# Dynamic convolution as matrices on one core: the engines' loops in another sequence, other first loads, and the gate product on GpSimd

### What does this kernel compute?

```
L0 attention (the stage of this change), H = 16 heads of d = 8, K = 31 taps:
  avg    = cumsum(x, axis=1) / (1, 2, ... L)
  ci     = avg by heads
  pc     = ci @ W_pe + b_pe              # 2K columns: dyn, gate
  energy = stt_energy + sigmoid(gate) * dyn
  w      = softmax(energy over the K taps), 0 before the first step
  out[t] = sum over k of w[t, k] * ci[t + k - (K - 1)]
  v      = out @ W_fc.T + residual; v = norm(v) * gamma + beta
L0 feed-forward: FP4-quantized weights and activations, silu(gate) * up, down
L1 attention: qkv, two test-time training steps with Newton-Schulz, output
L1 feed-forward: mixture of 8 experts, top 2, with capacity
```

### What does the change do?

It makes these edits:

- **Orders.** The four order lines are gone, each engine's loop calls its steps directly. TensorE: `turn`, the last two convolutions of the batch before, two energy products, convolution 0, the first two energy products of the batch after, `project`, convolution 1. VectorE: the bands of a batch are turned between the energies of the next, with band 0 already at the end of the turn before, as are `energy_rows` and `row_maximum` of group 0. ScalarE and GpSimd are woven likewise; `x_beta(b)` stands ahead of `normal_weights(b + 1, 1)` now. The quantization pieces come in the turns b = 3 to 7.
- **The gate product.** VectorE's `gated` is removed. ScalarE copies the dyn energies with their bias to a new buffer `dy` (`dynamic`), and GpSimd multiplies `dy` and `sg`. TensorE's next product into a bank waits for both copies and no longer for the product.
- **First loads.** W_pe comes in one transfer and not 16; the b_gate and W_fc transfers are issued by ScalarE and not by SyncE. W_fc's transpose is made in the turn b = 0.
- **Small things.** VectorE's memset of `ci_diag` goes to GpSimd, ahead of the weights, with that of `padded`. The inverse root of tiles 8 to 31 is made by a pow on GpSimd in place of ScalarE's square root and VectorE's reciprocal.

The core of the diff:

```diff
-            v.reciprocal(t0, root).then_inc(ln["step"].sem, ln["step"].unit)
+            if r:
+                base -= 1
+                t0 = root
+            else:
+                v.reciprocal(t0, root).then_inc(ln["step"].sem, ln["step"].unit)
...
+            pool.memset(ci_diag.rearrange("p s g i j d -> p (s g i j d)"), 0.0).then_inc(conv_zero.sem, conv_zero.unit)
+            pool.memset(padded, 0.0).then_inc(conv_zero.sem, conv_zero.unit)
...
+            def gated(b, g):
...
+                pool.wait_ge(sig_ready.sem, sig_ready.at(n + 1))
+                pool.wait_ge(dyn_ready.sem, dyn_ready.at(n + 1))
+                if n >= 2:
+                    pool.wait_ge(energy_ready.sem, energy_ready.at(n - 1))
+                pool.tensor_tensor(out=pr[0:GP, g % 2, :], in0=dy[0:GP, g % 2, :], in1=sg[0:GP, g % 2, :], op=ALU.mult).then_inc(prod_ready.sem, prod_ready.unit)
...
             for b in range(-1, NB):
...
+                normal_weights(b, 1)
+                less_maximum(b, 3)
+                normal_weights(b, 2)
+                normal_weights(b, 3)
+                gated(b + 1, 0)
+                gated(b + 1, 1)
+                average(b + 2)
+                gated(b + 1, 2)
+                less_maximum(b + 1, 0)
+                gated(b + 1, 3)
+                if b == -1:
...
+                    pool.tensor_tensor(out=std[:, FIRST_TILES:], in0=ve[:, FIRST_TILES:], in1=minus_half[:, 0:1].to_broadcast([P, NT - FIRST_TILES]), op=ALU.pow).then_inc(ln["std"].sem, ln["std"].unit)
+                less_maximum(b + 1, 1)
+                normal_weights(b + 1, 0)
+                less_maximum(b + 1, 2)
+                x_beta(b)
...
-            for h in range(H):
-                act.dma_start(w_pe[h * HD:(h + 1) * HD, :], L0_attn_W_pe).then_inc(first_in.sem, first_in.unit)
+            by_head = bass.AP(L0_attn_W_pe.tensor, L0_attn_W_pe.offset, [[0, H], [2 * K, HD], [1, 2 * K]])
+            act.dma_start(w_pe[:], by_head).then_inc(first_in.sem, first_in.unit)
+            act.wait_ge(zeroed.sem, zeroed.at(3))
+            for j in range(HG):
+                act.dma_start(b_gate[j * KP:j * KP + K, :], L0_attn_b_pe[K:2 * K].unsqueeze(1)).then_inc(first_in.sem, first_in.unit)
+            act.dma_start(w_fc[:], L0_attn_W_fc).then_inc(first_in.sem, first_in.unit)
...
+            def dynamic(b, g):
...
+                nc.scalar.activation(dy[0:GP, g % 2, :], bank[DYN[g % 2]][0:GP, :], ACT.Identity, bias=b_dyn[0:GP, :]).then_inc(dyn_ready.sem, dyn_ready.unit)
...
             normalised(1)
-            layernorm_root(act, 1, FIRST_TILES, NT)
...
+            dynamic(0, 0)
             for b in range(-1, NB):
...
+                gate(b + 1, 0)
+                gate(b + 1, 1)
+                dynamic(b + 1, 1)
+                conv_turned(b - 1)
...
+                energy(b + 1, 0)
+                gate(b + 1, 2)
+                dynamic(b + 1, 2)
+                energy(b + 1, 1)
+                gate(b + 1, 3)
+                dynamic(b + 1, 3)
+                energy(b + 1, 2)
+                exponentials(b + 1, 0)
+                energy(b + 1, 3)
+                exponentials(b + 1, 1)
+                normalised(b + 3)
+                diagonal(b + 1)
+                exponentials(b + 1, 2)
+                exponentials(b + 1, 3)
+                dynamic(b + 2, 0)
...
                 if n >= 2:
-                    pe.wait_ge(prod_ready.sem, prod_ready.at(n - 1))
+                    pe.wait_ge(sig_ready.sem, sig_ready.at(n - 1))
+                    pe.wait_ge(dyn_ready.sem, dyn_ready.at(n - 1))
...
+            pe.wait_ge(made2.sem, made2.at(5))
+            energy_parts(0, 0)
+            energy_parts(0, 1)
             turn(1)
...
             for b in range(-1, NB):
...
+                if b >= 0:
+                    turn(b + 2)
+                convolve(b - 1, 2)
+                convolve(b - 1, 3)
+                energy_parts(b + 1, 2)
+                energy_parts(b + 1, 3)
+                convolve(b, 0)
+                energy_parts(b + 2, 0)
+                energy_parts(b + 2, 1)
...
+                project(b - 1)
+                convolve(b, 1)
...
-            nc.vector.memset(ci_diag.rearrange("p s g i j d -> p (s g i j d)"), 0.0).then_inc(diag_zero.sem, diag_zero.unit)
...
             for b in range(-1, NB):
...
+                energy_rows(b + 1, 1)
+                turn_band(b, 1)
+                row_maximum(b + 1, 1)
+                energy_rows(b + 1, 2)
+                weight_sums(b + 1, 0)
+                energy_rows(b + 1, 3)
+                row_maximum(b + 1, 2)
...
+                weight_sums(b + 1, 1)
+                row_maximum(b + 1, 3)
+                turn_band(b, 2)
+                turn_band(b, 3)
+                weight_sums(b + 1, 2)
+                weight_sums(b + 1, 3)
+                if b >= 3:
+                    weight_levels(dve, b - 3)
+                scan(b + 3)
...
+                residual(b - 1)
+                turn_band(b + 1, 0)
+                energy_rows(b + 2, 0)
+                rows_of_ci(b + 2)
+                row_maximum(b + 2, 0)
```

185 lines of the change are left out of this document (87 added, 98 removed).

### What did one profiled run look like?

How to read it: one execution, slowest core, us unless ns; L and a number is a source line. 1 busy time by engine, 2 the same in 40 slices (tenths; PEclk the granted TensorE clock), 3 DMA queues, 4 the chain that set the end, 5 groups by cost and what they waited for, 6 DMA issues and landing times.

```text
span 1298.3 us, 16860 instructions
## 1 busy us (share of the span) xinstructions
PE 1022.7 (79%) x5265; PEld 663.9 (51%) x5265; DVE 854.5 (66%) x1960; ACT 483.0 (37%) x958; POOL 413.7 (32%) x350
## 2 busy tenths in 40 slices
PE   3477766368577679999998999999988871889991
PEld 1255545334574445555556555555646541666761
DVE  7678897787996867777775777777646662423320
ACT  2655664564355632222223222222332220445451
POOL 4344454343552350000000000000005656377776
PEclk9778888779898899999999999999999995899996
DMA  2556546100000320000630000000001213656432
GB/s 76 173 183 195 170 130 209 52 0 1 1 1 1 139 92 21 20 21 16 240 127 1 17 17 24 16 24 0 17 17 42 86 51 109 139 102 137 78 44 22
DMA packets 67282, 91.29 MB, mean 70 GB/s; under 512 B 11023, under 2 KB 45169, under 8 KB 66705
## 3 DMA queue, kind: packets, MB, share of 16 engines
q1 hardware_dynamic: 53457, 81.83, 20.0%
q0 software_dynamic: 13504, 8.62, 4.7%
q10 hardware_dynamic: 256, 0.03, 0.0%
HBM read 46.51 MB, written 44.80 MB: 70 GB/s over the span
## 4 chain that ended last, share of the span: by engine, by line
PE 47%; issue 5%; DVE 5%; POOL 3%; ACT 2%; DMA 1%; POOLq 0%; another core or an unknown queue 0%; SPq 0%; ACTq 0%; DVEq 0%
PE banks L1622 43%; PE banks L1657 2%; POOL out_dram L1142 1%; POOL expert_in_scratch L1104 1%; PE banks L1677 1%; ACT arena L1437 1%; POOL powers L1118 1%; ACT arena L1425 0%; DVE arena L2309 0%; PE banks L1825 0%; DVE arena L2343 0%; DMA arena<-expert_in_scratch 0%; ACT arena L1372 0%; DVE arena L2161 0%; DMA out_dram<-arena 0%
## 5 line engine op out<-in xcount | busy, mean ns | idle before, releaser
L1622 PE MATMUL banks<-arena 128*128 128x128 f32 (+3 forms) x1480 | 380.7, 394 | 14.5 <-ACT arena L1437 10.2
L1622 PEld LDWEIGHTS banks<-arena 128*128 128x128 f32 (+1 forms) x1480 | 202.4, 189 | 89.4 <-issue 60.9
L1142 POOL DMA_INDIRECT out_dram<-arena x80 | 126.0, 1575 | 69.0 <-issue 41.0
L1474 PE MATMUL banks<-arena 128*32 128x64 f32 (+1 forms) x1024 | 76.5, 251 | 64.6 <-DVE arena L1926 64.5
L1474 PEld LDWEIGHTS banks<-arena 128*32 128x32 f32 x1024 | 73.8, 134 | 69.6 <-DVE arena L1926 67.8
L1359 ACT ACTIVATE arena<-banks 128x512 f32<-128x512 f32 x64 | 38.2, 597 | 174.8 <-PE banks L1657 174.8
L1622 PEld LDWEIGHTS banks<-ttt_proj_w,arena 128*128 128x128 f32 x512 | 67.8, 194 | 31.4 <-issue 28.7
L1100 POOL IOTA arena<- 128x32 f32 x1 | 0.2, 215 | 262.5 <-DVE ttt_val_w L2172 262.5
L2111 DVE TENSOR_TENSOR arena<-arena,banks 128x512 f32<-128x512 f32 x64 | 44.0, 688 | 50.7 <-PE banks L1622 50.5
L1104 POOL DMA_INDIRECT expert_in_scratch<-arena,put_at x64 | 62.8, 982 | 33.1 <-issue 16.9
L1622 PE MATMUL banks<-ttt_proj_w,arena 128*128 128x128 f32 x512 | 68.6, 277 | 0.0
(11 more groups left out here) (345 smaller groups left out, 2082.1 us busy)
## 6 DMA issues: line engine op xcount, KB each, us to landing
band_scratch<-arena SPq DMA_DIRECT2D x32, 512.0 KB, 3.8
arena<-band_scratch SPq DMA_DIRECT2D x128, 128.0 KB, 2.9
arena<-expert_in_scratch SPq DMA_DIRECT2D x14, 589.5 KB
expert_in_scratch<-arena SPq DMA_DIRECT2D x4, 1244.5 KB
expert_in_scratch<-arena SPq DMA_DIRECT2D x5, 982.5 KB
arena<-kT_scratch SPq DMA_DIRECT2D x16, 256.0 KB, 2.6
arena<-k_scratch SPq DMA_DIRECT2D x16, 256.0 KB, 2.6
arena<-in_L_ffn_W_dram SPq DMA_DIRECT2D x16, 256.0 KB
```

Source lines behind the costliest of these rows:

```text
L1142: pool.indirect_dma_start(out=out_rows_dram, out_offset=bass.IndirectOffsetOnAxis(ap=y_at[0:r, s, j:j + 1], axis=0), in_=yo[0:r, q, j % 4, ...
L1474: m = nc.tensor.matmul(bank[ACC[b % 2]][rows_, t0:t1], ci_diag[:, b % 2, g, i].rearrange("p j d -> p (j d)"), band[:, n % NBAND, BL + i * ...
L1622: return nc.tensor.matmul(out_, lhsT, rhs, start=start, stop=stop)
```

### How fast was the old version?

| | |
|---|---|
| median of 3 runs | 1290.26 us (1289.82 to 1291.92) |
| the profiled execution | 1300.14 us, span 1298.3 us |
| granted TensorE clock, mean | 0.925 |
| PE busy | 1022.7 us, 79% of the span |
| DVE busy | 854.5 us, 66% |
| ACT busy | 483.0 us, 37% |
| POOL busy | 413.7 us, 32% |

### Did it help?

The edit saved 3.0% of the run time.

The changed kernel takes 1251.74 us (median of 4 runs, 1250.53 to 1252.51) against 1290.88 for the kernel before on the same chip (4 runs, 1289.82 to 1291.92): the ratio is 0.9696, interval 0.9679 to 0.9713. It is 39.1 us faster. The profiled execution has a span of 1250.7 us and took 1252.5.

What follows compares the result with a forecast made beforehand. No engine is full; the order in which engines pass one batch around bounds the kernel. Gains of 7.5 (head), 22.7 (seven batches) and 1.5 (tail) take 1298.3 to 1266.6, less 8.0 gives 1258.6 us; range 1248 to 1274.

Steps and rivals of the forecast that it cites:

- the ring: Convolution stage: engines pass one batch around, and this order sets the period, 18.8 us against 24.6.
- GpSimd's chain from product 2 to less 3: One batch: GpSimd's unbroken work from 6.05 to 16.9 us; ScalarE closes it at 18.2, handoffs make it 18.8.
- none of these gives the period by itself: One batch: engine totals of VectorE 17.8, ScalarE 17.5, GpSimd 16.8, TensorE 16 to 17.5 us don't set its length.
- Seven batches: From `energy_rows(0, 0)` to `energy_rows(7, 0)`: 21.7 + 29.2 + 5 x 18.8 + 4.4 = 149.3 us, a gain of 22.7.
- The head: Stage start to `energy_rows(0, 0)`: 23.8 us instead of 31.26, a gain of 7.5.
- two memsets of GpSimd cost nothing: Start of the stage: memsets of `ci_diag` and `padded`, 3.5 us each, lie beside the constants' transfers without cost.
- The tail: From `energy_rows(7, 0)` to the first group norm: 31.0 us, a gain of 1.5.
- The step from the span to the median: Whole kernel: the median lies 8.0 us below the profiled span of 1298.3, so 1266.6 becomes 1258.6.
- The constants did stall the ring: Batch 1, `x_beta(0)`: forecast stall of 9.5 to 10.4 us; the rival without it, 1249 us, had chance 0.10.
- The loads were not late enough to matter: Band loads in the batches: rival that they come late, 1271 to 1274 us, or 1278 with similar waits; chance 0.17.
- GpSimd did not make the ring slower than the old one: Batches: rival that GpSimd becomes the bound, kernel slower from about 3.5 us a product, 1305 at 4; chance 0.05.
- Nothing of the gain was lost behind the stage: Behind the first group norm: rival that the next stage waits for something else, no change, 1290 us; chance 0.02.

Runs made afterwards that it cites:

- first form of the head: Changed kernel with W_pe on a semaphore of its own and GpSimd's memset of `padded` moved behind `average(0)`: 1255.61 us, ratio 0.9730 to the kernel before.
- The product twice: Changed kernel with each gate product made twice on GpSimd, the first into a spare buffer: 1277.01 us, ratio 0.9898 to the kernel before.
- the product on VectorE: Changed kernel with the gate product back on VectorE and no copies on ScalarE, new orders kept: 1277.91 us, ratio 0.9909 to the kernel before.

### Why was the prediction right, and where it was off?

**The mechanism.** The forecast said that the ring, not an engine, sets the batch, that its longest arc becomes GpSimd's chain from product 2 to less 3, and that a product costs 1.27 us there. The price (1283 ns in the mean) is borne out, and so are the ring and the chain: GpSimd's rows below follow one another as laid out, and behind less 3 ScalarE's last exponential starts within 0.1 us. That this chain is the longest arc is borne out only in part. More work in it lengthened the batch by 4.1 of 4.9 us, but 2.7 of these follow from GpSimd's load; less work in it shortened a batch by 0.7 us at most, and once not at all. What I had not seen is that two engines come next, and close: "none of these gives the period by itself" holds for the quiet batches only by 0.7 us, the distance to ScalarE, and with a piece of the quantization in the batch VectorE's own work gives it. The chain in one batch, GpSimd in order of time (L996 product, L1013 less, L1024 weights, L1004 `x_beta`, L964 average):

```profile
97.60 1.28 POOL L996 TENSOR_TENSOR arena<-arena 128x512 f32<-128x512 f32 x1
98.84 1.02 POOL L1013 TENSOR_TENSOR arena<-arena 128x496 f32<-128x496 f32 x1
99.82 1.27 POOL L996 TENSOR_TENSOR arena<-arena 128x512 f32<-128x512 f32 x1
101.05 1.02 POOL L1013 TENSOR_TENSOR arena<-arena 128x496 f32<-128x496 f32 x1
102.84 1.02 POOL L1024 TENSOR_TENSOR arena<-arena 128x496 f32<-128x496 f32 x1 [0.77 <-DVE arena L1981]
103.96 1.02 POOL L1013 TENSOR_TENSOR arena<-arena 128x496 f32<-128x496 f32 x1
104.94 1.27 POOL L1004 TENSOR_TENSOR X<-X,beta 128x512 f32<-128x512 f32 x1
106.17 1.02 POOL L1024 TENSOR_TENSOR arena<-arena 128x496 f32<-128x496 f32 x1
107.14 1.02 POOL L1013 TENSOR_TENSOR arena<-arena 128x496 f32<-128x496 f32 x1
...
111.47 2.51 POOL L996 TENSOR_TENSOR arena<-arena 128x512 f32<-128x512 f32 x2 [0.56 <-ACT arena L1195]
113.94 1.28 POOL L964 TENSOR_TENSOR arena<-arena,inv_count 128x512 f32<-128x512 f32 x1
115.27 1.27 POOL L996 TENSOR_TENSOR arena<-arena 128x512 f32<-128x512 f32 x1
```

From product 2 (97.60) to the end of less 3 (108.16) is 10.6 us where I had 10.9 (16.9 - 6.05), and to the next product 2 (115.27) it is 17.67. I had 18.2 and then added 0.6 for ten handoffs. That addition is the larger half of the 1.1 us by which I was off: most of the chain is GpSimd behind GpSimd, and there the next instruction starts 0.05 us *before* the one ahead has ended (the product takes 1.28 and the next starts after 1.23, the others 1.02 and 0.98), while I had added up durations. The rest are 0.3 for that in the chain from product 2 to less 3, and 0.2 in ScalarE's part. The one wait inside the chain (0.77 us, for the sums of group 0) was in my sum already, as two of 0.4.

**Seven batches: 142.97 us measured, 149.3 forecast.** `energy_rows(b, 0)` started at 26.21, 49.00, 77.91, 96.84, 114.45, 134.16, 151.66 and 169.18. Batch 0 was 22.8 (forecast 21.7; pow 4.20 for 4.4), batch 1 28.9 (29.2; its stall 8.99 for 9.5 to 10.4), and the other five 18.9, 17.6, 19.7, 17.5 and 17.5 where I had 18.8 and 4.4 us of quantization among them: 91.3 against 98.4. The undisturbed period was 17.5 to 17.6, 1.2 to 1.3 below mine, 6 us in five batches. The quantization showed in one batch, with 2.1 us, and not in the two behind it, where I had 4.4 us in all; the 1.3 us of batch 2 are the wake of the stall, which I had not in the sum. Together these take off another 1.0 us.

**The head: 26.21, forecast 23.8.** The chain of the first layer norm moved up by 1.3 us and not 3.3. The step that failed is "two memsets of GpSimd cost nothing": `mean` waited for one of them. The tensor_tensors ahead of it ran beside the same memset in 0.17 us (6.67, above). With the memset gone (first form of the head), it was the two tensor_tensors at the front that were held, by GpSimd's two weights (L952, two SBUF inputs, `w_dyn` from 6.12 to 7.16). In order of time, in that kernel:

```profile
6.12 1.04 POOL L952 TENSOR_TENSOR w_dyn<-w_pe,own_head 128x496 f32<-128x496 f32 x1
6.40 0.79 DVE L515 TENSOR_TENSOR rs<-stats 128x8 f32<-128x8 f32 x1
...
7.22 0.96 DVE L517 TENSOR_TENSOR rs<-stats 128x8 f32<-128x8 f32 x1
...
8.63 0.17 DVE L523 TENSOR_SCALAR mean<-rs 128x8 f32<-128x8 f32 x1
```

The Trainium skill, SBUF — State Buffer, "Who interferes with whom", says this in three rules: a tensor_scalar can enter a mode with which it contends for the pair of ports that it shares with GpSimd; a VectorE instruction with two SBUF inputs contends with a GpSimd instruction that reads SBUF, but not with one that only writes; who comes second blocks wholly. The trace agrees with each: tensor_scalar held by the memset (2.15 us), tensor_tensor not held by it (0.17), tensor_tensor held by GpSimd's tensor_tensor (0.79 instead of 0.17). The prediction weighed this page for the loop and not for the head. In the loop it showed, though the batches were no longer for it: beside VectorE's tensor_tensor of the second quantization piece (L639, 146.68 to 147.97, two SBUF inputs) a pair of weights took 3.15 us in place of 2.00.

```profile
145.70 3.15 POOL L1024 TENSOR_TENSOR arena<-arena 128x496 f32<-128x496 f32 x2 [0.57 <-DVE arena L1981]
```

That batch took 17.5 us all the same. The second error of the head: I moved four issues off SyncE's queue and took the rest to be as fast as before, but where the same issues had taken 3.55 us (`b_dyn`) and 3.12 (`stt`), they took 4.17 and 5.46. ScalarE's queue issued beside the first of them, but it did so in the kernel before as well, and had ended before the second; why they took longer stays open. `w_dyn` came at 14.03 and not 11.3. From the first energy product to `energy_rows(0, 0)` it was 8.8, forecast 8.7.

**The tail: 29.53, forecast 31.0;** the last band is turned 26.8 us behind `energy_rows(7, 0)` where I had 27.8, and what follows it takes 2.8 for 3.2; and another 1.85 behind it, since the wait for the turned weights at the start of the feed-forward was covered too, which I had counted as untouched.

**The step from the span to the median.** The three terms are 5.05 + 29.0 + 2.93 = 36.99, with 1.85 behind 38.8. From before's span of 1298.3 the changed kernel's would be 1259.5, and it was 1250.7. The other 8.8 us are no work of the change: the profiled execution of before had lost them. The pow of the router in groups, first and last start, before and after:

```profile
L1118 POOL TENSOR_TENSOR powers<-powers x9: 1041/1669/1681, 967.3 to 1084.3; 128x8 f32<-128x8 f32 x7, 128x4 f32<-128x4 f32 x2
```

```profile
L1141 POOL TENSOR_TENSOR powers<-powers x9: 1037/1682/1699, 928.3 to 1036.0; 128x8 f32<-128x8 f32 x7, 128x4 f32<-128x4 f32 x2
```

The stretch lasts 117.0 us in that execution and 107.7 in the changed kernel, as in the profiles of all the experiments. That is 9.3 us, which covers the 8.8. I had taken off 8.0, the span of that execution less the median of the runs; but a run's time is 1.8 us longer than its span (1252.5 and 1250.7), so between span and span it is 9.2 with the 1290.88 of all four runs. The step was about right, without my knowing its place: that it came out so well is luck.

**The rivals.** The constants did stall the ring (8.99 us). The loads were not late enough to matter: VectorE waited 8.0 us for bands in all (L1998, above), in six waits of at most 2.2, though the DMA share is 0.72, as I had put it at 0.70. Here the prediction contradicts itself: its load lands at 21.4 and VectorE gets there at 21.2, which is a wait of 0.2 us and not a cover of 0.5; measured were waits of 0.97 and 0.91 in the quiet batches. It also takes 3.0 us off VectorE in one sentence and 2.8 in the next, on which nothing hangs. GpSimd did not make the ring slower than the old one, since the product cost 1.28 and not 3.5. Nothing of the gain was lost behind the stage.

### What carries over to other kernels?

When engines hand one batch around in a ring, write down the arc that each engine closes, from start to start and not from durations, and beside it what each engine is busy by itself, look for the instruction in a long arc that nobody in the ring waits for (here `x_beta`), and measure how near the next bound lies before you hope for its whole price. Moving work to an idle engine pays only together with an order that brings its inputs early; measured apart, the move cost 5 us without the new order and gave 9 with it, and the order's own gain in the batches was 6.5 or 21.6 us by where two instructions stood. A wait on a semaphore that covers more than the instruction needs is free until the schedule around it gets shorter.

### What did the hardware show beside that?

TensorE's granted clock was 0.86 in the batches of before and 1.00 in the changed kernel's, with the same matmuls: the engine stood 11.0 instead of 64.5 us behind the bands. A batch's matmuls kept TensorE busy for 17.44 us at 0.86 and for 15.93 at 1.00. I hadn't counted this; it may be a part of why the period came out shorter, but no run here shows how much. The product twice kept the clock at 1.00 with a batch of 21.7 us, and the product on VectorE had 0.87 at 23.0, so it isn't the length of the batch alone.

A pow on GpSimd took 2933 ns for 16 elements a partition and 4202 for 24, 0.16 us for each further element. GpSimd's product with two SBUF inputs took 1274 ns in the median of 32 and 1567 at most, with VectorE busy nine tenths of the time; the one stretched product lies beside the quantization, like the pair of weights above. Beside transposes and reductions none was.
